# A Mamba-2 block with routed experts: the turned B scaled by the decays on ScalarE instead of VectorE

**Trace summary.** One profiled execution on the slowest core, in us unless ns is written; L12 is line 12 of the kernel. 1 busy time (PEld: TensorE's weight loads), 2 busy tenths in 40 slices (PEclk: granted clock), 3 DMA queues, 4 the chain that ended last, 5 costly groups with the idle time before them and its releaser, 6 DMA issues. The chain is left out here.

```text
span 350.5 us, 8086 instructions
## 1 busy us (share of the span) xinstructions
PE 306.2 (87%) x2360; PEld 251.9 (72%) x2360; DVE 253.8 (72%) x588; ACT 182.0 (52%) x451; POOL 225.5 (64%) x204
## 2 busy tenths in 40 slices
PE   0686886989999999998979898999999999999970
PEld 0442322566776767866868898999999999999970
DVE  7918992499999999999774565766676666766630
ACT  2764578755857568575133444444444444444430
POOL 7760734760767677676701776768686868688684
PEclk9999899699999999999989999999999999999995
DMA  7999110421414235052231344434343444445340
GB/s 223 255 380 406 57 36 23 114 64 43 102 50 138 54 110 123 33 135 74 64 92 33 38 63 55 63 52 68 51 68 47 68 61 54 64 53 68 50 45 3
DMA packets 44646, 31.37 MB, mean 90 GB/s; under 512 B 6629, under 2 KB 41293, under 8 KB 44621
## 3 DMA queue, kind: packets, MB, share of 16 engines
q0 software_dynamic: 13568, 13.26, 20.4%
q1 hardware_dynamic: 28877, 16.77, 18.4%
q10 hardware_dynamic: 2176, 1.05, 1.1%
HBM read 13.59 MB, written 15.84 MB: 84 GB/s over the span
## 5 line engine op out<-in xcount | busy, mean ns | idle before, releaser
L525 POOL DMA_INDIRECT out<-work x71 | 116.1, 1636 | 41.5 <-issue 19.9
L1299 PE MATMUL bank<-work 128*128 128x128 f32 x852 | 117.1, 278 | 1.2 <-DVE work L923 0.8
L1299 PEld LDWEIGHTS bank<-work 128*128 128x128 f32 x852 | 108.2, 195 | 1.8 <-DVE work L923 1.0
L494 POOL DMA_INDIRECT sorted_rows<-rows,dest x64 | 68.9, 1076 | 24.0 <-issue 18.4
L1324 PE MATMUL bank<-xnT,work 128*128 128x128 f32 x426 | 59.3, 275 | 0.5 <-ACT work L721 0.5
L1053 DVE TENSOR_TENSOR work<-bank,work 128x384 f32<-128x384 f32 x71 | 39.5, 556 | 25.4 <-PE bank L1299 24.7
L721 ACT ACTIVATE work<-bank,work 128x128 f32<-128x128 f32 x71 | 26.1, 367 | 60.0 <-PE bank L1324 60.0
L1324 PEld LDWEIGHTS bank<-xnT,work 128*128 128x128 f32 x426 | 53.4, 192 | 0.7 <-issue 0.7
L803 DVE SCALAR_TENSOR_TENSOR work<-work,w_conv 128x512 f32<-128x512 f32 x72 | 52.4, 768 | 0.7
L1035 DVE COPY work<-w_exp 128x682 f32 x71 | 38.9, 548 | 15.5 <-issue 15.1
L713 ACT ACTIVATE work<-bank 128x384 f32<-128x384 f32 x71 | 34.8, 490 | 23.5 <-PE bank L1299 23.5
(11 more groups left out here) (156 smaller groups left out, 418.0 us busy)
## 6 DMA issues: line engine op xcount, KB each, us to landing
sorted_rows<-work POOLq DMA_DIRECT2D x9, 520.0 KB, 10.2
work<-sorted_rows SPq DMA_DIRECT2D x71, 65.0 KB, 1.9
work<-ecum_rows SPq DMA_DIRECT2D x16, 128.0 KB, 3.4
work<-work SPq DMA_DIRECT2D x16, 128.0 KB, 2.6
out<-acc SPq DMA_DIRECT2D x16, 128.0 KB, 2.7
w_exp<-in_w1T SPq DMA_DIRECT2D x1, 1364.0 KB
w_exp<-in_w2T SPq DMA_DIRECT2D x1, 1364.0 KB
out<-work POOLq DMA_INDIRECT x71, 3.3
```

The source lines that it names most:

```text
L494: gp.indirect_dma_start(out=sorted_rows, out_offset=bass.IndirectOffsetOnAxis(ap=dest[:, s, r:r + 1], axis=0), in_=rows[:, r, :], in_offse ...
L525: gp.indirect_dma_start(out=token_rows, out_offset=bass.IndirectOffsetOnAxis(ap=xin[w][:, D + 1:D + 2].bitcast(U32), axis=0), in_=yo[w], i ...
L1299: t = pe.matmul(to[:, P * k:P * k + P], weights[:, P * k:P * k + P], x, start=True, stop=True)
```

**Timings so far.**

| | before |
|---|---|
| median of 3 runs | 352.1 us |
| profiled execution, time | 352.26 us |
| its span in the trace | 350.5 us |
| TensorE busy | 306.2 us (87%) |
| VectorE busy | 253.8 us (72%) |
| ScalarE busy | 182.0 us (52%) |
| GpSimd busy | 225.5 us (64%) |
| from 125 to 142 us, of 17 us: TensorE, VectorE, ScalarE | 16.86, 16.48, 12.06 us |

**Task.**

```python
zxbcdt = einsum('bld,ed->ble', layernorm(u), in_proj_w)
z, xBC, dt = split(zxbcdt)                    # 256, 256 + 64 + 64, 2
dt = softplus(dt + dt_bias)
xBC = silu(causal_conv(xBC, conv_w) + conv_b) # 4 taps per channel
x, B, C = split(xBC)                          # x: 2 heads of 128
...
def step(state, inp):                         # over the 2048 tokens
    state = state * exp(dt_t * A) + dt_t * x_t * B_t
    y_t = state @ C_t + D_param * x_t
...
yn = rmsnorm(y * silu(z)) * norm_w
x = x + yn @ out_proj_w.T + experts(xn)
```

**Modification.** The two VectorE instructions that write `bw` go away. ScalarE writes `bw` with eight activations (four tiles, two heads), each on 64 columns with the scale read from `w_end`. They stand between its evacuation of the first and of the second convolution input of the next group. The semaphore that tells of `bw` is now raised by ScalarE. ScalarE's wait for the memory that `bw` takes over moves to its first stage; VectorE keeps that wait too.

```diff
+            def scaled_b(q):
+
+                act.wait_ge(p_T, CT * q + 3)
+                if from_(q, 1):
+                    act.wait_ge(p_st, q)
+                else:
+                    take_over_b(act)
+                for m in range(Q):
+                    for h in range(HEADS):
+                        t = act.activation(bw[:, m, h, :], bank[2][:, P * m:P * m + DS], ACT.Copy,
+                                           scale=w_end[:, bass.ds(Q * q + m, 1), h])
+                t.then_inc(s_bw, 1)
...
                 if has_i:
                     evac_pre(g, w, (0,))
+                if has_q:
+                    scaled_b(q)
                 if has_i:
                     evac_pre(g, w, (1,))
                 if from_(i, 2):
-                    if fixed(i) and i == 2:
-                        take_over_b(act)
                     squares(r)
...
-                def scan_inputs():
-                    if has_i:
-                        halo(g, w)
-                    ve_.wait_ge(p_T, CT * q + 3)
-                    if from_(i, 2):
-                        ve_.wait_ge(p_st, q)
-                    else:
-                        take_over_b(ve_)
-                    for h in range(HEADS):
-                        b_ = ve_.tensor_tensor(bw[:, :, h, :],
-                                               bank[2][:, :].rearrange("p (m n) -> p m n", m=Q)[:, :, 0:DS],
-                                               quad(w_end, q)[:, :, h].unsqueeze(2).to_broadcast([P, Q, DS]), ALU.mult)
-                    b_.then_inc(v_bw, 1)
+                if fixed(i) and i == 1:
+                    take_over_b(ve_)
...
                 if has_r:
                     gate(r, w)
-                scan_inputs()
                 if has_i:
+                    halo(g, w)
                     conv_taps(g, w, (0,))
...
-                    pe.wait_ge(v_bw, q + 1)
+                    pe.wait_ge(s_bw, q + 1)
```

More of the change, by code:

```diff
@@ L273, in build @@
                                                                 "decays_exped", "squares_ready"))
-        v_halo, v_tap, v_conv, s_xdt, v_bw, v_gT, v_mT, v_S, v_ye, v_yg, v_ms = (
+        v_halo, v_tap, v_conv, s_xdt, s_bw, v_gT, v_mT, v_S, v_ye, v_yg, v_ms = (
             sem(n) for n in ("halo_copied", "tap_added", "conv_ready", "xdt_ready", "bw_ready", "gT_ready",
@@ L1186, in scan @@
                         if from_(i, 2):
-                            pe.wait_ge(v_bw if h == 0 else v_gT, q)
+                            pe.wait_ge(s_bw if h == 0 else v_gT, q)
                         if from_(i, 3) and h == 0:
@@ L1289, in turn_rows @@
                 pe.transpose(bank[2][:, 0:P], xin[w][:, 0:D], ident[:, :]).then_inc(m_T, 1)
-            pe.wait_ge(v_bw, QUADS)
+            pe.wait_ge(s_bw, QUADS)
             pe.wait_ge(v_gT, QUADS)
```

**Forecast.** TensorE's order of work was taken to set the scan's period. Stages 3 to 7 +8.5 us, stage 2 +0.8, the last +0.3 and the first -0.4 made +9.2 us: 361.2 us, range 357.5 to 364.

**Outcome.** The kernel now needs 1.9% more time.

The changed kernel takes 359.35 us (median of four runs, 357.94 to 360.44) against 352.27 us for the kernel before beside it: a ratio of 1.0191, 95% interval 1.0150 to 1.0233. It is slower by 7.1 us.

What follows compares the result with a forecast made beforehand.

Steps and rivals of the forecast that it cites:

- The direction and the cause: ScalarE's activations between the two evacuations delay the z projection and all TensorE work behind it; slower, chance 0.93.
- VectorE does not set the period: Scan groups 2 to 7: TensorE's order sets the period, so VectorE's 0.75 us less per group returns nearly nothing.
- The strongest way to the other side: VectorE is the real limit, 0.75 us come back in seven stages, 347 us; any faster outcome had chance 0.04.
- the loss per stage, 5 x 1.7 = 8.5 us: Scan stages 3 to 7: eight ScalarE activations at 0.21 us each delay every later piece of TensorE's work.
- a little slack: Stages 3 to 7, ahead of the z projection: the wait for the second evacuation was taken as already there.
- The small terms: Scan stages outside 3 to 7: first -0.4 us, second +0.8 us, last +0.3 us.
- The first stage: First scan stage, where ScalarE's silu waits for the taps: VectorE's relief gives perhaps 0.4 us back, -0.4 us.
- the second: Scan stage 2, with about 0.9 us of slack ahead of the projection: +0.8 us.
- The last stage: Last scan stage, which has no evacuations: +0.3 us.
- the expert part carries the delay to the end: Expert part behind the scan: TensorE runs there without a gap, so the delay is carried to the end.

**Why the prediction was right, and the sizes that were off.**

**The direction and the cause were right.** The forecast was 361.2 us, range 357.5 to 364 (its sum of +9.2 us on 352.1 gives 361.3); measured were 359.35 us, 7.1 us slower than before. The main cause: the eight activations stand between ScalarE's evacuations of the first and the second convolution input, and TensorE's first z projection waits for the second, because it writes the PSUM bank that this evacuation reads. In stages 3 to 7 of the scan the projection started on average 6.84 us behind the transposition that opens a stage, where it had been 5.54 us, and TensorE's fixed order handed that on to all behind it: the five stages took 79.28 us in place of 72.26, so 7.02 us of the 7.7 us that the execution's span grew by. Put into the kernel before at the same place, with their result unused and VectorE still making `bw`, eight such activations gave the same five stages, 79.35 us, and 360.29 us in all. Put 3.5 us later in the stage, where ScalarE was idle, they gave 72.29 us and 351.37 us in all, where the kernel before, executed beside them, took 351.71 us. So neither the load on ScalarE nor the handing over of `bw` from another engine is the cause, but the place in the order.

**"VectorE does not set the period" was right.** In this stretch VectorE was busy for 70.53 of 72.26 us, and still relieving it was worth nothing: with its two instructions (0.75 us per stage) cut to one of 0.16 us and nothing added, the kernel took 352.27 us (ratio 1.0005) and the five stages 72.28 us. A busy share of 98% was not the limit: with the relief VectorE's waits in the five stages grew from 0.4 to 3.0 us, 2.4 us of them for ScalarE's first evacuation. The strongest way to the other side had VectorE as the real limit, so that 0.75 us would come back in seven stages and the time be 347 us; it falls with that run. The Trainium skill, Perfetto Trace Analysis, section Optimizing Scalar/DVE Operations, says that with a saturated VectorE it may make sense to offload some work to ScalarE. In this trace VectorE looked saturated and was not what the period hung on. The Trainium skill, Perfetto Trace Analysis, section Optimization Strategies, advises to optimize the engines that keep TensorE waiting on the critical path. That fits what was measured: in the changed kernel the z projections of the five stages waited 5.7 us for ScalarE.

**The mis-sized term was the loss per stage, 5 x 1.7 = 8.5 us; it measured 1.40 us, 7.02 us in all.** Eight activations of 64 columns put 1.57 us between the start of the first and the start of what follows, 0.196 us each, where 0.21 had been estimated from those of 128 columns. The Trainium skill, ScalarE: Activation LUTs, section What ACT_TABLE_LOAD costs, has 186 ns plus 0.833 ns per column, 93 ns more for an operand given by a pointer, and 93 ns of overlap between neighbours: an estimate of 239 ns for 64 columns, 1.9 us for eight. The measured 0.196 us decides. The second evacuation itself became 0.06 us longer, so that it ended 1.63 us later in the stage. But the projection had a little slack that the prediction put at nothing: before, the evacuation ended at 139.52 in the stage shown, and the projection started at 139.75, right behind TensorE's product before it; after, it starts 0.05 us behind the evacuation (145.31, 145.36). The prediction had read a row that named ScalarE as the one that ended the idle time of the weight load, but the matrix unit had no idle time there. On average over the five stages the projection started 0.38 us behind the evacuation before and 0.05 us after: 0.33 us of slack to be taken off, which leaves the 1.30 us by which it starts later. The remaining 0.10 us arise behind its start: from there to the next transposition TensorE took 9.02 us in place of 8.91.

**The small terms** were partly off in size, and their sum came out partly by luck. The first stage was forecast at -0.4 us and the second at +0.8; together they took +0.6, at clocks of 0.88 and 0.90 after, 0.78 and 1.00 before, so that the changed kernel alone does not tell the work from the clock. The kernel with the unused activations does for the second stage: it took 17.03 us against 16.09 at a clock of 1.00 in both, +0.94 us, close to the forecast; the first took 15.33 against 15.35 us at nearly the same clock. What the relief of VectorE gave in the first stage stays open. The last stage was forecast at +0.3 us and took +0.6, but at a clock of 0.88 against 1.00, and it took as long (13.81 us) in the kernel with the unused activations, which has none in its last stage. That these stages and an earlier start of the scan (0.5 us) add up to the +0.7 us that the forecast had for them is luck. That the expert part carries the delay to the end was right: 174.05 against 174.09 us.

**What to carry to other kernels.**

Before work is moved from a full engine to a half idle one, look at the place in the receiver's order where it lands and at who waits for the instruction behind it. Here 1.6 us of activations cost 1.4 us of each stage in one place and nothing in another 3.5 us later; with the real work one instruction pair further back, behind the second evacuation, the five stages lost 0.41 us each and the kernel's ratio to before was 1.0006 (0.9965 to 1.0046). And take the work away without putting it anywhere, to see what the relief alone is worth, before paying for it.

**What had not been expected.**

With `bw` made behind the second evacuation the state products started 0.40 us later behind the projection's start, on average, and the five stages grew by 2.05 us (74.31 us), yet the ratio shows no change of the kernel's time. In its trace stages 1 and 2 took 1.5 us less than before (29.97 against 31.44 us), the first at a clock of 0.88 in place of 0.78, and the last stage and the expert part 4.05 us more; whether any of this belongs to the change is open. The granted clock in the last scan stage was 0.88 in the changed kernel and with the spare activations between the evacuations, 0.78 with `bw` behind the second evacuation (the trace of the longest of ten executions, 355.43 us), and 1.00 in the other three traces, so that 13 to 15 us of the execution differ by up to 2 us between kernels whose work there is almost the same. In the kernel before the clock fell too, but later: it was 0.50 of full speed from 180 to 182 us, in the expert part, where in the changed kernel it was 0.50 from 176 to 178 us, inside the last stage.
